# Graph layer on one core: VectorE makes the segment masks of three edge tiles in one operation

**Trace summary.** One profiled execution on the slowest core, in us unless ns is written; L12 is line 12 of the kernel. 1 busy time (PEld: TensorE's weight loads), 2 busy tenths in 40 slices (PEclk: granted clock), 3 DMA queues, 4 the chain that ended last, 5 costly groups with the idle time before them and its releaser, 6 DMA issues.

```text
span 1510.8 us, 29253 instructions
## 1 busy us (share of the span) xinstructions
PE 1471.5 (97%) x6660; PEld 1181.3 (78%) x6660; DVE 1338.9 (89%) x3199; ACT 912.3 (60%) x1789; POOL 1160.8 (77%) x1220
## 2 busy tenths in 40 slices
PE   4999999999999999999999999999999999999997
PEld 3788888877888787778778777877877777787785
DVE  6999999997888888888888888888888888888885
ACT  3666666675666556656665665666566656656663
POOL 5677777755888788788878887887888788787886
PEclk9999999999999999999999999999999999999999
DMA  6677769844987887788788878877887888788773
GB/s 164 176 187 187 186 181 264 251 145 134 320 298 274 288 294 289 278 292 290 279 288 294 288 274 295 289 284 284 292 290 280 291 290 289 272 295 292 286 271 132
DMA packets 116513, 390.98 MB, mean 259 GB/s; under 512 B 34848, under 2 KB 35268, under 8 KB 116232
## 3 DMA queue, kind: packets, MB, share of 16 engines
q1 hardware_dynamic: 74056, 341.59, 63.5%
q0 software_dynamic: 42432, 49.12, 12.9%
HBM read 341.71 MB, written 128.39 MB: 311 GB/s over the span
## 4 chain that ended last, share of the span: by engine, by line
issue 29%; PE 24%; ACT 21%; DVE 20%; DVEq 3%; DMA 1%; POOL 1%; ACTq 0%; POOLq 0%; SPq 0%
ACT h_hi L644 11%; DVE a_out L1139 6%; PE ps_a L1204 6%; PE ps_a L1205 6%; PE ps_a L1207 6%; ACT n_turn L609 5%; PE ps_h L1240 2%; ACT n_turn L613 2%; ACT n_sum L611 2%; DVE ps_a L923 1%; DVE ps_a L917 1%; DVE ps_a L901 1%; DVE n_small L919 1%; DVE n_small L921 1%; DVE agg L1028 1%
## 5 line engine op out<-in xcount | busy, mean ns | idle before, releaser
L556 POOL TENSOR_TENSOR d_all<-d_all,a_out 128x512 f32<-128x512 f32 x391 | 504.1, 1290 | 153.1 <-ACT a_out L732 135.4
L732 ACT ACTIVATE a_out<-a_out,n_small 128x512 f32<-128x512 f32 x391 | 281.5, 720 | 433.8 <-DVE a_out L1139 433.8
L545 POOL DMA_INDIRECT xe<-edge_rows,node_idx x391 | 399.0, 1020 | 69.7 <-issue 37.4
L1204 PE MATMUL ps_h<-w_hi,h_hi 128*128 128x512 f32 x1044 | 424.4, 407 | 8.6 <-DVE h_lo L957 8.6
L1205 PE MATMUL ps_h<-w_lo,h_hi 128*128 128x512 f32 x1044 | 412.5, 395 | 0.0
L957 DVE SCALAR_TENSOR_TENSOR h_lo<-ps_c,h_hi 128x1536 fp32r<-128x1536 f32 x131 | 229.0, 1748 | 68.5 <-ACT h_hi L644 68.3
L1207 PE MATMUL ps_h<-w_hi,h_lo 128*128 128x512 f32 x1044 | 286.5, 396 | 0.0
L1204 PEld LDWEIGHTS ps_h<-w_hi,h_hi 128*128 128x128 f32 x1044 | 196.2, 188 | 53.9 <-issue 11.0
L1207 PEld LDWEIGHTS ps_h<-w_hi,h_lo 128*128 128x128 f32 x1044 | 196.4, 188 | 48.7
L946 DVE TENSOR_TENSOR ps_c<-x_turned,ps_m 128x1536 f32<-128x1536 f32 x131 | 228.7, 1746 | 2.8 <-PE ps_m L1225 1.5
L1205 PEld LDWEIGHTS ps_h<-w_lo,h_hi 128*128 128x128 f32 x1044 | 196.5, 188 | 42.1
(11 more groups left out here) (106 smaller groups left out, 1994.1 us busy)
## 6 DMA issues: line engine op xcount, KB each, us to landing
d_all<-x SPq DMA_DIRECT2D x130, 768.0 KB, 4.5
x_turned<-xt SPq DMA_DIRECT2D x130, 768.0 KB
out<-d_all SPq DMA_DIRECT2D x130, 768.0 KB, 3.7
edge_rows<-a_out SPq DMA_DIRECT2D x98, 256.0 KB, 3.8
xe<-edge_rows,node_idx POOLq DMA_INDIRECT x391
d_all<-sorted_dst SPq DMA_DIRECT2D x16, 384.0 KB, 4.2
w_rows<-wt SPq DMA_DIRECT2D x2, 1024.0 KB, 7.2
xe<-x,edge_idx POOLq DMA_INDIRECT x92, 4.4
```

Source lines behind the costliest of these rows:

```text
L545: pool.indirect_dma_start(gathered[0:rows, r, :], None, a_dram, bass.IndirectOffsetOnAxis(node_idx[0:rows, (k // U) % 3, k % U:k % U + 1], 0),
L556: nc.gpsimd.tensor_tensor(place, place, y[0:rows, n_place(k), :], ALU.add).then_inc(n_added, 1)
L732: nc.scalar.activation(y[0:rows, n_place(k), :], y[0:rows, n_place(k), :], ACT.Relu, scale=n_small[0:rows, (k // U) % 3, 4, k % U:k % U + ...
L1204: nc.tensor.matmul(ps[0:rows, :], hi[:, c, 0:rows], w_hi[:, w0 + c, :], start=(c == 0), stop=False)
```

**Timings so far.**

| what | value |
|---|---|
| time, median of 3 | 1511.41 us (1510.87 to 1511.54) |
| profiled execution | 1512.69 us, span 1510.8 us |
| PE busy | 1471.5 us, 97% of the span |
| DVE busy | 1338.9 us, 89% |
| ACT busy | 912.3 us, 60% |
| POOL busy | 1160.8 us, 77% |
| mean granted TensorE clock | 0.997 of full speed |
| masks, 98 operations | from 19.8 to 339.6 us |
| scans, 392 operations | from 22.0 to 343.8 us |

**Task.**

```python
h = jnp.maximum(_layernorm(x), 0.0)                      # eps 1e-5, no scale or shift
summed = segment_sum(h[src], dst, num_segments=N)
deg = segment_sum(ones(E), dst, num_segments=N)
neighbor_mean = summed / jnp.maximum(deg, 1.0)[:, None]
x = x + relu(einsum('of,nf->no', w, concat([h, neighbor_mean], -1)))
```

**Modification.**

`e_goes_on` makes the masks of half a body (three tiles) with one `tensor_tensor` of 384 columns. `goes_on` has two halves of three masks each instead of two masks. In the loop it is called after the scans of steps 2 and 5 of each body, for the next body; in the lead-in it is called for tiles 0 to 2 and for tiles 3 to 5. To make room, four setup rows (`descent`, `begins`, `not_last`, `sf_row`) and the scrap output of ScalarE's moments in the node stage (`n_turn`) are parts of one buffer.

```diff
-        descent = sb("descent", [TE, P])
+        row_room = sb("row_room", [P, F])
+        descent, begins, not_last, sf_row = (row_room[0:TE, n * P:(n + 1) * P] for n in range(4))
...
-        goes_on = sb("goes_on", [P, 2, P])
+        goes_on = sb("goes_on", [P, 2, EB // 2 * P])
...
-        n_turn = sb("n_turn", [P, F])
+        n_turn = row_room
...
-            def e_goes_on(it, k):
-                if not e_inside(it, k):
-                    return
-                it, k = later((it, k), EB, 0)
-                if k == 0 and isinstance(it, int) and it == 1:
-                    dve.wait_ge(first_targets, 32)
-                elif k == 0 and not is_first(it):
-                    dve.wait_ge(targets_loaded, (it - 1) * 16)
-                j = it * EB + k
-                nc.vector.tensor_tensor(goes_on[:, k % 2, :], d_all[:, bass.ds(j * P + 1, P)],
-                                        d_all[:, bass.ds(j * P, P)], ALU.is_equal).then_inc(e_mask, 1)
+            def e_goes_on(it, half):
+                tiles = EB // 2
+                if isinstance(it, int):
+                    tiles = min(tiles, TE - it * EB - half * tiles)
+                if tiles <= 0:
+                    return
+                if half == 0 and isinstance(it, int) and it < 2:
+                    dve.wait_ge(first_targets, it * 16 + 16)
+                elif half == 0:
+                    dve.wait_ge(targets_loaded, (it - 1) * 16)
+                j = (it * EB + half * (EB // 2)) * P
+                nc.vector.tensor_tensor(goes_on[:, half, 0:tiles * P], d_all[:, bass.ds(j + 1, tiles * P)],
+                                        d_all[:, bass.ds(j, tiles * P)], ALU.is_equal).then_inc(e_mask, 1)
...
-                dve.wait_ge(e_mask, it * EB + k + 1)
+                dve.wait_ge(e_mask, it * 2 + k // (EB // 2) + 1)
...
+                mask = goes_on[:, k // (EB // 2), k % (EB // 2) * P:(k % (EB // 2) + 1) * P]
...
-            dve.wait_ge(first_targets, 16)
-            for k in range(2):
-                e_goes_on(0, k)
+            e_goes_on(0, 0)
...
-            e_goes_on(0, 2)
+            e_goes_on(0, 1)
...
             def edge_step(it, k):
                 if k % 2 == 1:
...
                     e_aggr_step(it, (k + 5) // 2)
-                    e_goes_on(it, k + 3)
                 else:
...
                         e_chain_op(c + 1, it, (k + 4) // 2)
-                    e_goes_on(it, k + 3)
                     e_chain_op(CHAIN - 1, it, (k + 4) // 2)
+                if k % 3 == 2:
+                    e_goes_on(it + 1, k // 3)
                 e_stats_step(it, k + EB + 1)
                 e_low(it, k + 2)
```

More of the change, by code:

```diff
@@ L80, in build @@
         d_all = sb("d_all", [P, 1 + EP], I32)
-        descent = sb("descent", [TE, P])
+        row_room = sb("row_room", [P, F])
+        descent, begins, not_last, sf_row = (row_room[0:TE, n * P:(n + 1) * P] for n in range(4))
         descents = sb("descents", [TE, 1])
         unsorted_flag = sb("unsorted_flag", [1, 1], I32)
-        begins = sb("begins", [TE, P])
         run_begin = sb("run_begin", [TE, P])
@@ L87, in build @@
         rdeg_row = sb("rdeg_row", [TE, P])
-        not_last = sb("not_last", [TE, P])
         scatter_row = sb("scatter_row", [TE, P])
-        sf_row = sb("sf_row", [TE, P])
         rdeg_col = sb("rdeg_col", [P, TE])
@@ L1027, in e_scan @@
                 it, k = later((it, k), EB, 0)
+                mask = goes_on[:, k // (EB // 2), k % (EB // 2) * P:(k % (EB // 2) + 1) * P]
                 scanned = nc.vector.tensor_tensor_scan(
-                    agg[:, k % 3, c, :], goes_on[:, k % 2, :], ps_h[k % 2][:, c * P:(c + 1) * P],
+                    agg[:, k % 3, c, :], mask, ps_h[k % 2][:, c * P:(c + 1) * P],
                     0.0 if first else agg[:, (k - 1) % 3, c, P - 1:P], ALU.mult, ALU.add)
```

**Effect.** Run time stayed within half a per cent, up by 0.36%.

The changed kernel takes 1516.96 us (median of 6, 1516.23 to 1519.17) against 1511.49 us before (6 runs, 1510.87 to 1511.92): ratio 1.0036, 95% interval 1.0026 to 1.0046, 5.5 us slower. The profiled execution took 1519.17 us with a span of 1517.4 us, the highest of the six.

A forecast was written before the change was run, and what follows sets the result against it. The prediction took TensorE to bound the steady edge stage, so nearly all of VectorE's 9 us saving would become idle time; only the first body or so gains: 1511.4 - 0.6 = about 1510.8 us, range 1508.6 to 1513.0.

The forecast's parts named there:

- The change removes VectorE work: Edge-stage masks: three single masks at 0.83 us become one of 0.54 us, saving about 0.095 us a tile, 9 us of VectorE.
- VectorE is full, but half a microsecond ahead: Steady edge stage: the scan freeing a tile's PSUM ends 0.47 us before its turn, so VectorE does not hold TensorE.
- TensorE bounds the steady edge stage, so its rate does not follow VectorE's load: Edge stage: 248 matmuls in 50 us from 100 us, 250 from 250 us, where VectorE already has 1.05 us idle.
- At most 0.76 us was to be won in the first body or so: First body, where VectorE also makes the low weights: some eight tiles gain 0.095 us each, 0.76 us at most.
- The slower way: Mask of three, a burst before low part and next scan: 32 bursts each hold TensorE 0.12 us, 1515.2 us; chance 0.06.

**Why the prediction was wrong: what a mask costs depends on its place.**

**The outcome.** The prediction was 1510.8 us (1508.6 to 1513.0), a gain too small to tell from none. The change made the kernel 5.5 us slower (1516.96 against 1511.49 us). The main cause is that VectorE's program takes longer per body (the loop over six tiles) although the masks' instructions take less: 19.53 us instead of 19.04 us. TensorE's own pace is 19.40 us, so VectorE, which had 0.36 us a body to spare, now sets the pace and lags. What shows it: with the masks left single and only the even ones moved behind the last operation of the chain for the inverse deviation, VectorE took 19.61 us a body and the kernel 1517.37 us, a loss as large as that of the whole change (ratio 1.0036 in both). That the two are equal is partly chance: per body VectorE lost 0.57 us there and 0.49 us here, and in the profiled executions the product of tile 96 came 4.6 us and 6.0 us later than in the kernel before. With one mask of three put back in front of that operation, VectorE took 19.16 us, TensorE returned to 19.40 us and the kernel took 1514.44 us. So the place accounts for the slow bodies and for the larger part of the loss: with the masks of three in better places 1.6 to 2.5 us of it stayed, and their cause is open (below).

**"The change removes VectorE work", about 0.095 us a tile.** This step failed, and it is the one that the forecast rests on. The durations were right: 0.55 us was measured for 384 columns, where 0.54 us had been estimated. But I took the length of an instruction for the time that it adds, and so put the mask's place at nothing. A single mask of 0.276 us added 0.09 us in even steps (0.72 against 0.63 us from last scan to next moments), because it filled the wait between two dependent chain operations, and 0.14 us in odd steps (3.02 against 2.88 us), where it lay partly under VectorE's wait for ScalarE's high part (the moments came 0.19 us later, the low part behind them 0.14 us). All six cost about 0.64 us a body: 19.04 us, less the 18.40 us that steps without a mask add up to (three of 2.88 us and three of 3.255 us, the mean of 3.24 and 3.27 us). The two masks of three cost 1.13 us: 0.73 us behind the chain (3.98 us less 3.255 us) and 0.40 us in the odd step (3.28 us less 2.88 us). Where 6 x 0.276 us - 2 x 0.54 us = 0.58 us a body had been put down as a gain, there was a loss of 0.49 us.

On the Trainium skill's page VectorE: DVE Perf Modes, section Rules for kernel authors, it says of chained operations "Minimize op *count*, not sems". The masks are not part of the chain, so the sentence does not speak of them; here the count fell by 65 and the time rose by 5.5 us, and it cannot be carried over to an independent operation that stands in a chain's waits.

**"VectorE is full, but half a microsecond ahead."** The prediction took 0.47 us, from a scan's end at 207.55 us to the turn of a tile at 208.02 us, for VectorE's lead. This step failed too: it is the wrong pair. The scan that ended at 207.55 us read the tile turned at 204.78 us; the turn at 208.02 us writes the other PSUM buffer, whose scans had ended near 204.0 us (202.43 + 1.58 us). By that buffer VectorE was 4.0 us ahead, and after the change it was still 1.6 us ahead or more in the steady bodies. The bound that a late VectorE meets is another one: scans, ScalarE's high part, `he`, turn. Before, `he` had ended 0.4 us ahead of the turn or more, from tile 12 on, and the distance grew. After, it ends 0.05 us ahead of one turn in each body, one of the six tiles takes 3.33 to 3.37 us in place of 3.23 us, and TensorE's body grows from 19.40 to 19.53 us. In the 50 us windows TensorE issues 246, 247, 248 and 244 matmuls from 100 to 300 us, where it had been 248, 250, 248 and 250.

**TensorE bounds the steady edge stage, so its rate does not follow VectorE's load.** Half right. TensorE did bound the kernel before, and the even matmul counts were good evidence of it. What they did not tell is how near VectorE was in the first half of the stage: 0.36 us of 19.40 us. VectorE's busy share of 50.00 us in 50 us from 100 to 150 us was the warning. It showed an engine catching up with no time to spare, and the prediction read it as harmless.

**At most 0.76 us was to be won in the first body or so.** No run shows such a gain. In the profiled executions the product of the first tile came 0.4 us later than before and that of tile 12 0.6 us later. The 0.4 us need not be the change: the first product of four other kernels with the wide first mask came between 0.2 us earlier and 0.1 us later than before.

**The slower way was named, and its size was put down as unlikely.** The prediction had the right kind of rival: the mask of three as a burst ahead of the low part and the next scans, 0.12 us lost in each of 32, 1515.2 us. The runs showed a different mechanism with a similar sum: in the steady bodies 0.13 us was lost per body, not 2 x 0.12 us, and the rest of the loss fell in the last bodies. The width by itself does not hold TensorE back in the steady bodies: with both masks of three in odd steps, where there is no chain, it ran at 19.40 us a body. Its chance of 0.06 was far too small for an engine that was full in the same windows.

**Where the 6.0 us of the profiled edge stage went.** In the profiled executions, and against the kernel before, the products stand 0.4 us late at the first tile, 0.6 us at tile 12, 2.2 us at tile 72, 3.1 us at tile 84, 5.8 us at tile 90 and 6.0 us at tile 96. So the steady bodies lose 1.6 us between tiles 12 and 72, and the last bodies, where VectorE has the node stage's moments as well, lose 3.8 us. The kernel before entered them with a lead of 4.95 us, from the start of a tile's low part on VectorE to the loads of its product that wait for it, the one after with 2.89 us, and the six tiles from 84 on took 23.74 instead of 21.05 us: TensorE waited 2.6 us for one `he`, and the clock then read 0.88 and 0.78 in two stretches of 5 us. With the wait for the target list moved away from the mask, the steady bodies lost only 0.03 us each, but the lead was 3.45 us and the six tiles took 23.19 us; the kernel took 1515.62 us. Most of the loss thus falls where a lead was needed, and the lead is lost long before that. The slower clock does not make the difference between these two executions: the kernel before has a stretch like it in the node stage (0.91 and 0.75 in two windows of 5 us from 375 us on), which weighs as much as the one after (5 x (0.09 + 0.25) us against 5 x (0.12 + 0.22) us, both 1.7 us of full speed, an estimate). With single masks behind the chain the same six tiles took 23.22 us with a clock of 1.00. Only how much of the 23.74 us falls to it stays open.

**What stays open.** Three kernels with masks of three in better places took 1.6 to 2.5 us more than before, though TensorE kept 19.40 us in their steady bodies: 1513.62 us with both in odd steps, 1513.88 us with both ahead of the last chain operation, 1514.44 us with one there. In their profiled executions 0.4 to 1.0 us of it lies by the end of the edge stage (21.5 us against 21.05 us for the six tiles), and in the first two 1.2 to 1.5 us more in the node stage, 0.9 to 1.0 us of it by its fifteenth group of three tiles; the profiled execution of the third (1513.08 us) lay 1.4 us under its median and shows little of its loss. The shared buffer alone took 1512.46 us, with an interval that holds no change (its lead at tile 84 was 5.25 us, and its six tiles took 20.81 us), so it is not shown to be the reason, nor fully cleared of a part of it. Why a wider mask costs something there was not settled.

**What to carry to other kernels.**

On an engine that works through its program in the order written, as VectorE does in these timelines, an instruction's price is the time by which the next one moves, not its duration. Before merging or moving a small operation, read in the timeline what stands on both sides of it: between two dependent operations it may be nearly free (0.09 us for a mask of 0.28 us here), and behind them it costs its whole length (0.32 us). When two engines are both full, compare how long each needs for a loop body while it is catching up; a margin of 2% (19.04 against 19.40 us here) can be spent by one operation in the wrong place (19.53 against 19.16 us), and a lead that looks idle may be what a later, denser stage lives on.

**What the runs showed of the hardware that I had not expected.**

- Two dependent VectorE operations on 2 elements in the interval between scans start 0.16 us apart (204.47 and 204.63 us), for an operation of 0.13 us; with a 128-column mask of 0.28 us between them they start 0.26 us apart, and the moments behind them come 0.09 us later.
- A semaphore wait that stands right behind a waiting chain operation in VectorE's program seems to cost time although the profile names no engine or transfer that it waited for: moving it, and the working out of its count, ahead of the chain took 0.10 us off the idle time before the mask, and VectorE's body went from 19.53 to 19.43 us. Which of the two cost the 0.10 us is not shown.
- TensorE's busy time stayed at 50.00 us in 50 us while it issued 246 instead of 248 matmuls: small waits of this kind are seen in the counts, not in the busy time.
